# Softmax denominators of an attention block in two TensorE terms instead of one

**Profile.** One profiled execution on the slowest core, in us unless ns is written; L12 is line 12 of the kernel. 1 busy time (PEld: TensorE's weight loads), 2 busy tenths in 40 slices (PEclk: granted clock), 3 DMA queues, 4 the chain that ended last, 5 costly groups with the idle time before them and its releaser, 6 DMA issues.

```text
span 182.6 us, 3145 instructions
## 1 busy us (share of the span) xinstructions
PE 169.0 (93%) x1144; PEld 88.2 (48%) x1144; DVE 132.3 (72%) x206; ACT 115.2 (63%) x184; POOL 145.5 (80%) x87
## 2 busy tenths in 40 slices
PE   7979979999999968999999999999999999989960
PEld 7847645444644444536545564445543553434410
DVE  3289776577587796787787777788778777519994
ACT  3477396886799285874789278919683764067400
POOL 4149829999999999999999999999999999960000
PEclk9999999999999999999999999999999999999997
DMA  4910000000000101001100110001100210010302
GB/s 128 355 49 4 0 0 0 5 0 2 0 5 1 49 10 63 0 1 59 61 0 3 56 61 4 1 6 57 57 0 5 61 57 0 1 59 4 116 18 96
DMA packets 4206, 6.64 MB, mean 36 GB/s; under 512 B 696, under 2 KB 1376, under 8 KB 4192
## 3 DMA queue, kind: packets, MB, share of 16 engines
q1 hardware_dynamic: 4192, 6.45, 10.3%
HBM read 4.26 MB, written 2.13 MB: 35 GB/s over the span
## 4 chain that ended last, share of the span: by engine, by line
PE 73%; DVE 16%; issue 3%; DMA 3%; ACT 2%; SPq 1%; DVEq 0%; ACTq 0%
PE attn L880 24%; PE scores L825 21%; PE wide L803 11%; DVE chunk_max L594 5%; PE scores L900 5%; PE scores L782 4%; PE scores L789 3%; DVE misc L628 3%; DVE prob_sum L648 3%; PE misc L888 2%; DVE y_out L637 2%; DMA inv_all<-inverse_rows 2%; SPq L229 1%; PE scores L803 1%; ACT q_hi L388 1%
## 5 line engine op out<-in xcount | busy, mean ns | idle before, releaser
L310 POOL TENSOR_TENSOR prob_sum<-prob_sum,probs 128x1024 f32<-128x1024 f32 x42 | 99.9, 2379 | 4.3
L594 DVE TENSOR_REDUCE chunk_max<-wide 128x1 fp32r<-128x1024 f32 x60 | 73.4, 1223 | 28.5 <-PE wide L803 28.4
L461 ACT ACTIVATE probs<-scores 128x1024 f32<-128x1024 f32 x64 | 62.9, 1022 | 36.7 <-PE scores L825 36.0
L880 PE MATMUL attn<-probs,values 128*64 128x512 f32 x256 | 62.4, 605 | 0.0
L803 PE MATMUL wide<-k_hi,q_hi 64*128 64x512 f32 x120 | 28.9, 478 | 1.9 <-DVE chunk_max L594 1.2
L880 PEld LDWEIGHTS attn<-probs,values 128*64 128x64 f32 x256 | 15.4, 136 | 28.9 <-issue 28.1
L825 PE MATMUL scores<-q_hi,key_hi 64*128 64x512 f32 x128 | 27.1, 419 | 0.0
L825 PE MATMUL scores<-q_lo,key_hi 64*128 64x512 f32 x128 | 25.5, 392 | 0.0
L825 PE MATMUL scores<-q_hi,key_lo 64*128 64x512 f32 x128 | 25.3, 390 | 0.0
L803 PEld LDWEIGHTS wide<-k_hi,q_hi 64*128 64x128 f32 x120 | 11.2, 183 | 26.9 <-DVE chunk_max L594 18.9
L310 POOL TENSOR_TENSOR prob_sum<-probs 128x1024 f32<-128x1024 f32 x7 | 18.9, 2707 | 3.5 <-ACT probs L461 3.5
(11 more groups left out here) (117 smaller groups left out, 171.6 us busy)
## 6 DMA issues: line engine op xcount, KB each, us to landing
x_T<-in_x_turned_dram SPq DMA_DIRECT2D x8, 256.0 KB, 4.9
inv_all<-inverse_rows SPq DMA_DIRECT2D x14, 128.0 KB, 2.9
out_dram<-y_out SPq DMA_DIRECT2D x7, 256.0 KB, 2.0
out_dram<-y_out SPq DMA_DIRECT2D x2, 128.0 KB, 1.7
max_rows<-max_T SPq DMA_DIRECT2D x14, 4.0 KB
packed<-in_packed_dram SPq DMA_DIRECT2D x1, 192.0 KB, 3.6
packed<-in_packed_dram SPq DMA_DIRECT2D x1, 131.0 KB, 2.7
inverse_rows<-inv_T SPq DMA_DIRECT2D x7, 4.0 KB
```

The lines of the kernel that those rows point to most:

```text
L310: nc.gpsimd.tensor_tensor(prob_sum[b % 2][:, :], so_far[:, :], probs[i][:, :], ALU.add).then_inc(sum_done, 1)
L461: nc.scalar.activation(probs[i][:, :], scores[flip_of(b, i)][:, :], ACT.Exp, scale=SCALE).then_inc(exp_done, 1)
L594: nc.vector.reduce_max(chunk_max[:, p, j:j + 1], made_in[:, :], AX.X).then_inc(max_done, 1)
L880: product = nc.tensor.matmul(attn[x_half * C:(x_half + 1) * C, :], values[b][:, t * C:(t + 1) * C], probs[i][:, x_half * HALF:(x_half + 1) ...
```

**Starting point.**

- median of 3 runs: 185.21 us (184.88 to 185.32)
- profiled execution, its own time: 184.49 us
- its span in the trace: 182.6 us
- TensorE (PE) busy: 169.0 us, 93%
- GpSimd (POOL) busy: 145.5 us, 80%
- VectorE (DVE) busy: 132.3 us, 72%
- ScalarE (ACT) busy: 115.2 us, 63%
- granted TensorE clock: 0.99 of full speed on average
- shares of the chain that ended last: PE 73%, DVE 16%, issue 3%, DMA 3%, ACT 2%, POOL none

**Computes.**

```python
xf = group_norm(x, gamma, beta).reshape(B, N, C)      # B = 8, N = 1024, C = 64
q, k, v = xf @ wq + bq, xf @ wk + bk, xf @ wv + bv
attn = softmax(einsum('bnc,bmc->bnm', q, k) * C**-0.5)
out = einsum('bnm,bmc->bnc', attn, v) @ wp + bp
return (xf + out).reshape(B, H, W, C)
```

**Change tried.** For images 0 to 6, GpSimd makes six additions instead of seven, and the eighth tile's probabilities go into the denominators as a term of their own: TensorE makes four products with ones of that tile and four of the sum of the other seven, accumulated in the same PSUM region. The exponentials of an image's eighth tile, which overwrite the tile of the image before, now wait for that image's denominators instead of its last addition. The last image is made as before.

```diff
-    SUMS = T - 1
+    SUMS = T - 2
...
-            for i in range(1, T):
+            for i in range(1, T - 1):
                 sum_probs(0, i)
...
                     sum_probs(b - 1, T - 2)
-                    sum_probs(b - 1, T - 1)
                 sum_probs(b, 1)
...
             sum_probs(LAST - 1, T - 2)
-            sum_probs(LAST - 1, T - 1)
...
                     act.wait_ge(pv_done, T * (b - 1) + i + 1)
-                    act.wait_ge(sum_done, SUMS * (b - 1) + max(i, 1))
+                    if i < T - 1:
+                        act.wait_ge(sum_done, SUMS * (b - 1) + max(i, 1))
+                    else:
+                        act.wait_ge(den_made, b)
...
-            def denominators(b, term, to):
-                queries = term[:, :].rearrange("p (t g q) -> p g t q", t=T, g=DEN_TILES)
-                for g in range(DEN_TILES):
-                    product = nc.tensor.matmul(to[g * ROWS:(g + 1) * ROWS, 0:PIXELS // DEN_TILES], ones[:, 0:ROWS],
-                                               queries[:, g], start=True, stop=True)
+            def denominators(b, to):
+                pe.wait_ge(exp_done, T * b + T)
+                pe.wait_ge(sum_done, SUMS * (b + 1))
+                for term in (probs[T - 1], prob_sum[b % 2]):
+                    queries = term[:, :].rearrange("p (t g q) -> p g t q", t=T, g=DEN_TILES)
+                    for g in range(DEN_TILES):
+                        product = nc.tensor.matmul(to[g * ROWS:(g + 1) * ROWS, 0:PIXELS // DEN_TILES], ones[:, 0:ROWS],
+                                                   queries[:, g], start=(term is not prob_sum[b % 2]),
+                                                   stop=(term is prob_sum[b % 2]), skip_group_check=True)
                 product.then_inc(den_made, 1)
...
-                pe.wait_ge(sum_done, SUMS * b)
-                denominators(b - 1, prob_sum[(b - 1) % 2], misc)
+                denominators(b - 1, misc)
...
-            pe.wait_ge(last_sum_done, SUMS)
+            pe.wait_ge(last_sum_done, T - 1)
             last_denominators(b, wide)
```

**Outcome.** Slower: a run takes 2.9% more time than it did.

The changed kernel took 190.72 us in the median (189.88 to 195.06, four runs) beside 185.26 us for the kernel before (four runs): a ratio of 1.0294, 95% interval 1.0242 to 1.0345. The profiled execution took 190.69 us, its span is 188.8 us, 6.2 us more than before.

A forecast was written before the change was run, and what follows sets the result against it. The prediction took TensorE to bound the kernel where the change acts. A cost of +3.0 us and a gain of about -2.8 us made about +0.2 us; leaning a little higher, it forecast 185.6 us, range 184.2 to 188.2.

The forecast's parts named there:

- The cost, 0.43 us a stage for the second term: On TensorE, without slack: eight more matmul records in each of seven images, estimated 0.43 us each, +3.0 us in all.
- The division cannot run while a GpSimd sum runs: On VectorE (L628): the division seems unable to start during a GpSimd sum; its own work is about 0.6 us.
- The gain, 1.85 us in image 2 and 0.2 to 0.3 us in each of the next four: At L628, which gates y_out: GpSimd, one sum less, stands idle there, so the division gives back about 2.8 us in all.
- The rival: GpSimd's sum starts first and holds the division up by 2.4 us in several images, 190 us or more: At L628: GpSimd's next sum, free 0.02 us after L628 begins, wins; L628 waits 2.4 us; 190 us or more; no separate chance.

**Why the prediction was wrong.**

The forecast was 185.6 us, +0.2 us from a cost of 3.0 and a gain of 2.8; the kernel took 190.72 us, 1.0294 times the kernel before (1.0242 to 1.0345). A stage is counted by the image whose scores are made in it. The main cause: in stages 4 and 5 GpSimd's first sum of the image started before VectorE's division and blocked it, so that the division's record lasted 2.75 and 2.64 us instead of 0.70, and TensorE, whose next products need the PSUM buffer that the step behind the division (y_out) frees, stood for 2.51 and 2.52 us. Behind the second wait TensorE ran partly at 1.2 GHz (granted clock 0.65 to 0.73 of full), and the same work took 1.55 us more.

- *The cost, 0.43 us a stage for the second term.* It held: eight more records took 1.07 instead of 0.64 us, and two kernels that differ by this term alone, with no division blocked, have stages of 19.71 and 19.29 us. In the last stage it hid behind VectorE (20.91 us before, 20.94 after), so it was paid in six stages, not seven.
- *The division cannot run while a GpSimd sum runs.* It held, with 0.70 us for the division's own work instead of the 0.6 taken. The blocked division ended 0.56 us after the sum; with the landing of the inverses held back by 1.46 us it ended 0.55 us after it all the same. The Trainium skill, in "SBUF — State Buffer", "Who interferes with whom", says that a VectorE instruction with two SBUF inputs contends with a GpSimd instruction that reads SBUF, that the port pair they share is an exclusive lock, and that issue order decides who blocks; the trace agrees, both ways: the sum that came second took 2.84 instead of 2.38 us.
- *The gain, 1.85 us in image 2 and 0.2 to 0.3 us in each of the next four.* This is the step that failed. Stage 2 gained 1.8 us before the cost (21.10 to 19.74 us), and stages 3 and 6 gained 0.2 and 0.4. In stages 4 and 5 the gain turned into a loss of about 2.2 us each. The forecast let GpSimd stand idle there until the second tile's exponentials, and assumed that the division then always goes first.
- *The rival: GpSimd's sum starts first and holds the division up by 2.4 us in several images, 190 us or more.* It named the mechanism and came near the size, but was left outside the range. The size is in part luck: two blocked divisions make about 4.4 us, and 1.55 us came from the lower clock, which the rival did not have. The rival compared the end of the exponentials with the start of the division, and took that start as fixed. The division also waits for the inverses, which a DMA lands. In stage 4 VectorE was free for it 0.12 us ahead of the sum's start and in stage 5 0.31 us ahead, but the inverses landed 0.31 and 0.60 us after that; in stages 2 and 3, where they were in time, the division led by 0.10 and 0.09 us. The full GpSimd of before had hidden this: there the last sum of the image before occupied GpSimd to just past the division's start, so the division was held up by only about 0.1 us in stages 3 and 4, 0.2 us in stage 5 and 0.3 us in stage 6.

The cause is shown by forcing it. With the inverses held back in stages 4 and 5 the changed kernel took 190.53 and 192.18 us beside 184.14 to 185.20 for the kernel before; with the same delaying stores, but GpSimd's sum made to wait for the division, 185.63 to 188.25 (medians 191.36 and 187.37). So the order makes about 4 us there, and the rest above the kernel before, some 2.7 us, stays with the forced lateness. With GpSimd's sum made to wait for the division and no added delay it took 183.54 to 184.85 us. And the unaltered changed kernel, measured on another occasion, had no blocked division in its trace; the four fastest of its ten executions took 183.76 to 185.40 us, 0.9961 of before (0.9882 to 1.004). Six others took 186.74 to 195.60 us without a trace, so how often a division is blocked is not known. The sum forecast, about no change, is then what the change makes where the division stays ahead; the measured 3% is the price of a race that the change opened.

What stays open is why the inverses of stages 4 and 5 landed 0.31 and 0.60 us too late in the first measurement and in time on the other occasion, with the same program. The spread was issued about 2.4 us ahead of the start of stages 4 and 5 in both traces, so it was the transfer that took longer (3.2 us in the median of its two halves, against 3.0). At least one packet of instruction loading fell into the same stretch as the spread in both traces, ahead of stage 4 and ahead of stage 5, so that alone does not explain it. Nor do the runs tell the chip from the moment.

**What to carry to other kernels.**

An engine that becomes idle changes the order in which instructions of two engines start, and where the two exclude each other, the order decides: before relieving one, list all that the other waits for, DMA landings too, and compare the lead with their scatter. Here the lead was 0.1 to 0.3 us, and the landings came up to 0.6 us late. One semaphore that makes the idle engine wait for the short instruction on the path (0.70 us) took the race away, at a cost that lay off the path.

**What the runs showed of the hardware.**

- A blocked VectorE instruction shows no wait: its record starts when it is free to go and is stretched. 0.70, 1.61 and 2.75 us are the same division, and what tells is that the record ends 0.55 to 0.61 us after GpSimd's.
- VectorE's next step (y_out, one 128x512 operand in PSUM and one in SBUF) took 0.75 us each time, also in the middle of a GpSimd sum: it is not blocked.
- After idle waits of about 2.5 us TensorE's clock fell in three of the four traced cases: not in stage 4 of the changed kernel, but in its stage 5 (0.65 to 0.73 granted) and in both stages of the kernel with the inverses held back (0.64 and 0.70). After waits of 0.95, 1.22 and, in the kernel before, 1.99 us it stayed at 1.00. That the wait is the cause is not shown: in the execution of 192.64 us of the kernel whose sum waits for the division, the clock fell to 0.52 in 10 to 12 us behind 4 us in which TensorE was busy throughout.
